# First stage: attention weights and context loaded and multiplied ahead of the second block of x

### What does this kernel compute?

```python
def _L0_attn_ref(x, q_weight, v_weight, out_w, out_b):
    q = jnp.einsum('tbm,mhd->tbhd', x, q_weight)
    squared_dist = q_sq[:, None] + q_sq[None, :] - 2.0 * jnp.einsum('tbhd,sbhd->tsbh', q, q)
    attn_weights = softmax(-squared_dist * inv_sqrt_d, axis=1)
    A = jnp.einsum('mhd,nhd->hmn', q_weight, q_weight) * inv_sqrt_d
    XA = jnp.einsum('tbm,hmn->tbhn', x, A)
    PXA = jnp.einsum('tsbh,sbhm->tbhm', attn_weights, XA)
    PXAV = jnp.einsum('tbhm,mhd->tbhd', PXA, v_weight).reshape(x.shape[0], x.shape[1], -1)
    return PXAV @ out_w.T + out_b
...
x = x + _L0_attn_ref(_layernorm(x), ...)        # the stage that the change is in
x = x + _L0_xattn_ref(_layernorm(x), ctx, ctx, Wq, bq, Wk, bk, Wv, bv, Wo, bo)
x = x + _L0_ffn_ref(_layernorm(x), Ws, bs, W1, b1, W2, b2)     # 8 experts of 256 rows each
```

### Which lines change?

The loads of the output weights, the v weights and the context go ahead of x block 1, with a semaphore for each of the two weights. TensorE's warm-up is cut from 26 products to 10; behind it come `owT`, `MT` and `ctxT`, two more warm-up products, and only then the transposes of block 0. `cols` goes ahead of the q product of block 0, and `N` ahead of the first transposes of `Wq`. DVE normalises two of the four tiles of block 1, and its row sums of block 3 are split around the differences of block 0. From `KV` 1 on, each K and V product stands one place earlier in TensorE's and ScalarE's lists, the mix transposes of block 3 stand later, and DVE's `low_parts(2)` stands before `weigh(3)`.

```diff
--- before.py
+++ after.py
@@ -227,7 +227,7 @@
 
 
         ld_x = [sem(f"ld_x{j}") for j in range(NJ)]
-        ld = {n: sem(f"ld_{n}") for n in ("cols", "ctx", "wqa", "attw", "outb", "small", "ws", "wq", "wk", "wv")}
+        ld = {n: sem(f"ld_{n}") for n in ("cols", "ctx", "wqa", "ow", "attv", "outb", "small", "ws", "wq", "wk", "wv")}
         xn3_stored = sem("xn3_stored")
         x2_stored = sem("x2_stored")
         ident_ready, mask_ready, consts_ready, ones_ready = (
@@ -339,10 +339,10 @@
 
             load_x(0)
             sp.dma_start(wqa[:], wq_s).then_inc(ld["wqa"], 16)
+            sp.dma_start(owa, ow_s).then_inc(ld["ow"], 16)
+            sp.dma_start(wva, wv_s).then_inc(ld["attv"], 16)
+            sp.dma_start(ctx_sb, ctx_rows).then_inc(ld["ctx"], 16)
             load_x(1)
-            sp.dma_start(ctx_sb, ctx_rows).then_inc(ld["ctx"], 16)
-            sp.dma_start(owa, ow_s).then_inc(ld["attw"], 16)
-            sp.dma_start(wva, wv_s).then_inc(ld["attw"], 16)
             load_x(2)
             load_x(3)
             sp.dma_start(Wq[:], chunked(A["L0_xattn_Wq"])).then_inc(ld["wq"], 16)
@@ -517,66 +517,65 @@
             act.dma_start(b1_raw[:], A["L0_ffn_b1"].rearrange("e (c p) -> (e c) p", p=P)).then_inc(ld["cols"], 16)
             act.dma_start(ws_sb[:], chunked(A["L0_ffn_Ws"])).then_inc(ld["ws"], 16)
             act.dma_start(outb_bc[:], row_broadcast(A["L0_attn_out_b"], D)).then_inc(ld["outb"], 16)
+            ps = bank_full(act, "owT")
+            a.activation(owT[:], v3(ps[:], MC), ACT.Copy).then_inc(owT_ready, 1)
             normalise(0, (0,))
             act.dma_start(bo_bc[:], row_broadcast(A["L0_xattn_bo"], D)).then_inc(ld["small"], 16)
             act.dma_start(bs_bc[:], row_broadcast(A["L0_ffn_bs"], E)).then_inc(ld["small"], 16)
             act.wait_ge(ld_x[0], 16)
-            xnT_evac(0)
             ps = bank_full(act, "ctxT")
             a.activation(ctxT[:], v3(ps[:], MC), ACT.Copy).then_inc(ctxT_ready, 1)
-            q_evac(0, 0)
-            normalise(1, (0, 1))
-            q_evac(0, 1)
-            normalise(1, (2, 3))
-            ps = bank_full(act, "owT")
-            a.activation(owT[:], v3(ps[:], MC), ACT.Copy).then_inc(owT_ready, 1)
-            squares(0)
-            xnT_evac(1)
+            xnT_evac(0)
             ps = bank_full(act, "cols")
             a.activation(WqT[:, :, D - 1], ps[:, 0:NC], ACT.Copy).then_inc(bq_placed, 1)
             a.activation(bias_cols[:], ps[:, 0:3 * NC], ACT.Copy).then_inc(cols_ready, 1)
             a.activation(b1_cols[:], ps[:, 32:32 + E * FC], ACT.Copy).then_inc(cols_ready, 1)
 
             a.activation(gate_mean[:], ps[:, P:P + E], ACT.Copy).then_inc(cols_ready, 1)
+            normalise(1, (0, 1))
+            q_evac(0, 0)
+            q_evac(0, 1)
+            xnT_evac(1)
+            squares(0)
+            ps = bank_full(act, "N")
+            a.activation(Nw[:], v3(ps[:], MC), ACT.Copy).then_inc(Nw_ready, 1)
 
             act.wait_ge(bq_placed, 1)
             act.wait_ge(cols_ready, 3)
             weights_of(0)
             normalise(2)
             q_evac(1)
-            ps = bank_full(act, "N")
-            a.activation(Nw[:], v3(ps[:], MC), ACT.Copy).then_inc(Nw_ready, 1)
-            squares(1)
             KV_evac(0)
             xnT_evac(2)
+            squares(1)
+            KV_evac(1)
             normalise(3)
             weights_of(1)
+            q_evac(2)
             xnT_evac(3)
-            q_evac(2)
             G_evac(0)
             mixT_evac(0)
             squares(2)
-            KV_evac(1)
+            KV_evac(2)
+            weights_of(2)
             G_evac(1)
-            weights_of(2)
             q_evac(3)
             mixT_evac(1)
             squares(3)
-            KV_evac(2)
-            G_evac(2)
+            KV_evac(3)
             weights_of(3)
             H_high = act_H(act)
-            KV_evac(3)
+            G_evac(2)
+            KV_evac(4)
             H_high(0)
             mixT_evac(2)
-            KV_evac(4)
             G_evac(3)
+            KV_evac(5)
             H_high(1)
-            KV_evac(5)
             G_evac(4)
-            mixT_evac(3)
             H_high(2)
             KV_evac(6)
+            mixT_evac(3)
             H_high(3)
             G_evac(5)
             H_high(4)
@@ -591,9 +590,16 @@
             v = nc.vector
 
             def statistics(j, var_ready):
-                for t in range(T):
+                row_sums(j, range(T))
+                row_variances(j, var_ready)
+
+            def row_sums(j, tiles):
+                for t in tiles:
                     ins = v.bn_stats(stats[:, t * NJ + j, :], X[:, t * NJ + j, :])
-                order(ins)
+                if T - 1 in tiles:
+                    order(ins)
+
+            def row_variances(j, var_ready):
                 for t in range(T):
                     ins = v.bn_aggr(mv[:, t * NJ + j, :], stats[:, t * NJ + j, :])
                 ins.then_inc(var_ready, 1)
@@ -670,19 +676,29 @@
 
             dve.wait_ge(ld_x[0], 16)
             statistics(0, var1_ready)
-            dve.wait_ge(powers, 1)
-            for t in range(1, T):
-                i = t * NJ
-                v.tensor_scalar(xn1[:, t], X[:, i], mv[:, i, 0:1], rstd[:, i:i + 1], ALU.subtract,
-                                ALU.mult).then_inc(xn1_ready, 1)
-            for j in range(1, NJ):
-                dve.wait_ge(ld_x[j], 16)
-                statistics(j, var1_ready)
-            differences(0)
+            def normalised(j, tiles):
+                dve.wait_ge(powers, j + 1)
+                for t in tiles:
+                    i = t * NJ + j
+                    v.tensor_scalar(xn1[:, t], X[:, i], mv[:, i, 0:1], rstd[:, i:i + 1], ALU.subtract,
+                                    ALU.mult).then_inc(xn1_ready, 1)
+
+            normalised(0, range(1, T))
+            dve.wait_ge(ld_x[1], 16)
+            statistics(1, var1_ready)
             dve.wait_ge(mask_ready, 1)
             ps = bank_full(dve, "MT")
             v.tensor_tensor(MTs[:], v3(ps[:, 0:MC * P], MC), mask16[:].unsqueeze(1).to_broadcast([P, MC, P]),
                             ALU.mult).then_inc(MT_ready, 1)
+            dve.wait_ge(ld_x[2], 16)
+            statistics(2, var1_ready)
+            dve.wait_ge(full[1], where["T01"][1] + 1)
+            normalised(1, range(2, T))
+            dve.wait_ge(ld_x[3], 16)
+            row_sums(3, range(2))
+            differences(0)
+            row_sums(3, range(2, T))
+            row_variances(3, var1_ready)
             distances(0)
             WqT_evac(0)
             weigh(0)
@@ -704,9 +720,9 @@
             distances(3)
             scale(2)
             add_residual(1)
+            low_parts(2)
             weigh(3)
             H_low = dve_H(dve)
-            low_parts(2)
             H_low(0)
             statistics2(0)
             dve.wait_ge(consts_ready, 1)
@@ -729,7 +745,7 @@
             low_parts(6)
             low_parts(7)
 
-        WARM_UP = 26
+        WARM_UP, WARM_AGAIN = 10, 2
 
         def pe_part1(pe):
             t = nc.tensor
@@ -802,9 +818,25 @@
 
             pe.wait_ge(ident_ready, 1)
 
-            for _ in range(WARM_UP):
-                t.matmul(banks[7][:, 0:P], ident[:], ident[:], start=True, stop=True)
-            xn_transpose(0)
+            def warm_up(products):
+                for _ in range(products):
+                    t.matmul(banks[7][:, 0:P], ident[:], ident[:], start=True, stop=True)
+
+            warm_up(WARM_UP)
+            pe.wait_ge(ld["ow"], 16)
+            ps = bank_free("owT")
+            for m in range(MC):
+                for k in range(MC):
+                    mm = t.transpose(ps[:, m * D + k * P:m * D + (k + 1) * P], owa[:, k, m * P:(m + 1) * P], ident[:])
+            filled(mm, "owT")
+            pe.wait_ge(ld["wqa"], 16)
+            pe.wait_ge(ld["attv"], 16)
+            ps = bank_free("MT")
+            for m in range(MC):
+                for k in range(MC):
+                    s = slice(m * P, (m + 1) * P)
+                    mm = t.matmul(ps[:, s], wva[:, k, s], wqa[:, k, s], start=k == 0, stop=k == MC - 1)
+            filled(mm, "MT")
             pe.wait_ge(ld["ctx"], 16)
             ps = bank_free("ctxT")
             for m in range(MC):
@@ -812,21 +844,8 @@
                     o = m * CB * CK + k * P
                     mm = t.transpose(ps[:, o:o + P], ctx_sb[:, k, m * P:(m + 1) * P], ident[:])
             filled(mm, "ctxT")
-            pe.wait_ge(ld["wqa"], 16)
-            q_product(0)
-            pe.wait_ge(ld["attw"], 32)
-            ps = bank_free("owT")
-            for m in range(MC):
-                for k in range(MC):
-                    mm = t.transpose(ps[:, m * D + k * P:m * D + (k + 1) * P], owa[:, k, m * P:(m + 1) * P], ident[:])
-            filled(mm, "owT")
-            ps = bank_free("MT")
-            for m in range(MC):
-                for k in range(MC):
```

(30 more changed lines are left out.)

### What did one profiled run look like?

How to read it: one execution, slowest core, us unless ns; L and a number is a source line. 1 busy time by engine, 2 the same in 40 slices (tenths; PEclk the granted TensorE clock), 3 DMA queues, 4 the chain that set the end, 5 groups by cost and what they waited for, 6 DMA issues and landing times.

```text
span 346.5 us, 6274 instructions
## 1 busy us (share of the span) xinstructions
PE 315.2 (91%) x2227; PEld 280.4 (81%) x2227; DVE 288.1 (83%) x662; ACT 190.5 (55%) x378; POOL 205.1 (59%) x261
## 2 busy tenths in 40 slices
PE   7888999998989999999999983149999999999995
PEld 7777787765679999999999982138999998999995
DVE  2889899988788988888888788678698899899973
ACT  1676765458646565566664564782317557552430
POOL 2778898752484458887788865702346516534334
PEclk9999999999999999999999998556999999999999
DMA  8970000000000406134241519301158768613222
GB/s 238 363 286 1 3 0 0 2 2 1 0 2 15 139 15 211 39 118 143 72 136 45 184 42 295 136 0 33 32 158 235 207 207 243 167 30 62 30 30 47
DMA packets 23998, 34.40 MB, mean 99 GB/s; under 512 B 1800, under 2 KB 20448, under 8 KB 23840
## 3 DMA queue, kind: packets, MB, share of 16 engines
q1 hardware_dynamic: 20112, 29.36, 26.0%
q0 software_dynamic: 3024, 4.33, 6.8%
q10 hardware_dynamic: 832, 0.32, 0.4%
HBM read 27.71 MB, written 6.29 MB: 98 GB/s over the span
## 4 chain that ended last, share of the span: by engine, by line
PE 66%; DVE 19%; POOL 6%; ACT 3%; issue 3%; DMA 1%; POOLq 0%; DVEq 0%; ACTq 0%
PE bank L986 8%; PE bank L988 8%; PE bank L987 8%; PE bank L1800 6%; PE q_banks L986 4%; PE q_banks L988 4%; PE q_banks L987 4%; PE bank L1026 4%; PE bank L1801 3%; DVE flags_all L1531 2%; PE q_banks L1650 2%; PE q_banks L751 2%; PE bank L769 2%; POOL acc L422 1%; PE bank L798 1%
## 5 line engine op out<-in xcount | busy, mean ns | idle before, releaser
L1893 POOL DMA_INDIRECT out_x<-ybuf,idx x15 | 24.9, 1663 | 40.9 <-DVE ybuf L1919 38.7
L1800 PE MATMUL bank<-W,h_hi 128*128 128x512 f32 x112 | 40.8, 405 | 0.1
L986 PE MATMUL bank<-H,PT_hi 128*128 128x256 f32 x128 | 36.5, 285 | 0.3
L1853 POOL DMA_INDIRECT xg<-xn_rows,idx x16 | 20.9, 1305 | 26.5 <-DVE idx L1952 22.5
L1188 ACT ACTIVATE prob<-prob 128x1024 f32<-128x1024 f32 x16 | 16.9, 1058 | 35.2 <-DVE prob L1368 35.2
L988 PE MATMUL bank<-H,PT_lo 128*128 128x256 f32 x128 | 36.2, 283 | 0.0
L987 PE MATMUL bank<-H,PT_hi 128*128 128x256 f32 x128 | 36.2, 283 | 0.0
L1830 ACT ACTIVATE hbuf<-bank,b_cols 128x256 f32<-128x256 f32 x32 | 13.4, 472 | 37.1 <-PE bank L988 37.1
L1801 PE MATMUL bank<-W,h_lo 128*128 128x256 f32 x112 | 31.4, 280 | 0.0
L1230 POOL TENSOR_TENSOR prob<-prob,rsum 128x1024 f32<-128x1024 f32 (+1 forms) x16 | 28.7, 1798 | 1.6 <-DVE rsum L1345 1.5
L986 PEld LDWEIGHTS bank<-H,PT_hi 128*128 128x128 f32 x128 | 24.5, 191 | 1.4 <-issue 0.7
(11 more groups left out here) (305 smaller groups left out, 1103.4 us busy)
## 6 DMA issues: line engine op xcount, KB each, us to landing
W_raw<-in_L_ffn_W SPq DMA_DIRECT2D x8, 1024.0 KB, 5.6
W_in<-in_L_ffn_W SPq DMA_DIRECT2D x8, 1024.0 KB, 6.4
X<-in_x SPq DMA_DIRECT2D x4, 512.0 KB, 6.7
xn_rows<-xn SPq DMA_DIRECT2D x16, 128.0 KB, 1.7
out_x<-X SPq DMA_DIRECT2D x4, 512.0 KB, 3.6
Wq<-in_L_xattn_Wq SPq DMA_DIRECT2D x1, 1024.0 KB, 11.2
Wk<-in_L_xattn_Wk SPq DMA_DIRECT2D x1, 1024.0 KB, 13.6
Wv<-in_L_xattn_Wv SPq DMA_DIRECT2D x1, 1024.0 KB, 14.9
```

The lines of the kernel that those rows point to most:

```text
L986: t.matmul(out_ps, hi, rhs_hi, start=first, stop=False)
L1800: t.matmul(v3(banks[6 + h][:], 2), h_hi[:, f, hs], W2[:, f, :, p], start=f == 0, stop=False)
L1853: g.indirect_dma_start(xg[:, s, h], None, xn3_dram, bass.IndirectOffsetOnAxis(ap=idx[:, e, h:h + 1], axis=0), bounds_check=last_row, oob_i ...
L1893: g.indirect_dma_start(out_flat, bass.IndirectOffsetOnAxis(ap=idx[:, e, h:h + 1], axis=0), ybuf[:, h], None, bounds_check=last_row, oob_is ...
```

### How long did it take before?

| | |
|---|---|
| time, median of 3 runs | 348.17 us (347.89 to 348.82) |
| time of the profiled execution, its span | 348.21 us, 346.5 us |
| PE busy in the span | 315.2 us (91%) |
| DVE busy | 288.1 us (83%) |
| ScalarE (ACT) busy | 190.5 us (55%) |
| GpSimd (POOL) busy | 205.1 us (59%) |
| mean granted TensorE clock | 0.961 of full speed |

### Did it help?

The kernel now needs 0.84% more time.

The changed kernel takes 351.3 us (median of 8 runs, 350.56 to 352.63) against 348.5 us for the kernel before (8 runs, 347.79 to 350.53). The ratio is 1.0084 with an interval of [1.0059, 1.0109]: 0.84% slower, where 0.45% faster was forecast. The profiled execution took 350.71 us with a span of 349.0 us, 2.5 us more than before.

What follows compares the result with a forecast made beforehand. GpSimd was taken to set the pace from 25 us, TensorE to be the bound from 57.5 to 88 us. Gains of 1.9 + 0.3 = 2.2 us, cut to about 1.6 us, gave 346.6 us, between 345.2 and 348.6.

Steps and rivals of the forecast that it cites:

- The first differences come 0.1 to 0.2 us later: Ahead of the first block: x block 1 lands near 10.2 us behind four loads, delaying DVE's first differences by 0.1 to 0.2 us.
- The mix transposes of block 0: GpSimd's pace: TensorE, freed of 2.3 us, ends a 0.46 us hold on GpSimd; with the later start 0.3 us gained.
- KV product 4, 1.9 us, leaves TensorE's full stretch: TensorE's backlog, 57.5 to 88 us: KV product 4 moves ahead of the mix transposes of block 2, gaining 1.9 us.
- the low part of G 2 ahead of the weighing of block 3: On DVE, in TensorE's full stretch: delays block 3's mix by up to 1.3 us, so about 1.6 us is counted on.
- The other side: First block 3.5 us late through x block 1 and ScalarE's q copies: net 349.5 us; slower by over 0.3% given 0.14.

### Why was the prediction wrong?

The main cause. I forecast 346.6 us, 1.6 us faster; the time went from 348.5 to 351.3 us. The change makes TensorE wait 2.11 us and 2.53 us in one piece for PSUM banks that ScalarE and DVE free, where before no wait of TensorE in this stage was longer than 0.94 us once it had begun, and behind each of the two the granted clock stood at 0.50 (1.2 GHz) for three microseconds and more. With dummy products in these two gaps, every other piece of work and its order as changed, the clock stayed at 1.00, the K product of the context behind the first gap took 1.03 us instead of 1.92 us, the scores of the cross-attention, where the stage ends, started 2.27 us earlier (88.36 instead of 90.63 us, 87.46 us before the change), and the kernel took 348.92 us. So 2.27 of the 3.17 us lost in this stage are the half clock, by one profiled execution of each kernel; the median times differ by 2.4 us. The Trainium skill, "TensorE: Matmul & The Clock Gate", Part 1: The HAM clock gate, says that the clock follows how busy TensorE has been of late and has only a full and a half ratio; its section "HAM oscillation — how this bites in real kernels" tells of a kernel whose matmuls wait for a DMA and then start slow. The trace agrees on the two ratios, 1.00 and 0.50, and on slow products behind a wait. It differs in that the first products behind the wait were not slow yet: G product 4 took 1.14 us, as before the change, and the clock fell about 1 us behind its start.

The other 0.9 us. With ScalarE's copy of the transposes of block 3 (`xnT`) put back ahead of its copy of the q product of block 2, and the second gap filled with dummy products, the scores started at 87.63 us, 0.73 us earlier than with both gaps only filled (88.36 us), and the kernel took 348.22 us, as before (ratio 0.9993 [0.9962, 1.0024]). What is then left, 0.17 us, is within what two executions differ by: x block 0 alone landed at 4.67 to 5.08 us in the eight profiled ones.

Step by step:

- *The first differences come 0.1 to 0.2 us later.* Nearly right. They started at 15.83 us instead of 16.06 us, and x block 0 had landed 0.24 us earlier in that execution: no shift of the head itself. The second block of x, which I put near 10.2 us, had landed by 9.59 us.
- *The mix transposes of block 0 (those of its result, behind GpSimd's additions) stop holding GpSimd back for 0.46 us.* Wrong. The diff swaps two items in ScalarE's list, which my description of the change left out: the q copy of block 2, which waits for the mix of block 0, now stands ahead of the `xnT` copy of block 3, which frees the banks of those transposes. TensorE idled 2.11 us for it, and GpSimd's wait grew to 0.84 us. With the two swapped back the transposes started at 34.01 instead of 35.88 us, GpSimd's wait for them was gone (its pair sums of block 1 started at 36.24 us, 37.16 us before the change), and the kernel took 349.53 us. I had freed TensorE and not checked what frees its banks.
- *KV product 4, 1.9 us, leaves TensorE's full stretch (57.5 to 88 us), and the stage ends 1.6 us earlier.* This is the term that carried the forecast, and here it was worth nothing: with the clock kept up and the first gap gone, 2.27 us of dummy products fitted ahead of G product 4 and the kernel still took 348.22 us. Before the change TensorE was 96% busy in this stretch, yet G product 4 follows a chain beside it: pair sums of block 3 on GpSimd, scaling on DVE, low part of G 3 on DVE (what is left of G chunk 3 once ScalarE's copy is taken off), banks free. Before the change the banks came free at 67.59 us and G product 4 started at 67.78 us, so less work for TensorE ahead of it could bring 0.19 us at most. In the run with the clock kept up it started at 68.06 us. The 1.9 us was also read high: from the start of KV product 4 to that of the product behind it were 1.74 us (58.49 to 60.23 us). I did note that the low part of G 2 ahead of the weighing of block 3 delays the mix, up to 1.3 us, but took it only as a discount. With `xnT` copied first, the pair sums of block 2 were 0.91 us ahead of before (47.57 against 48.48 us), and those of block 3, behind that low part, were not (59.86 against 59.80 us); through the scaling they set when G product 4 can start.
- *The other side: x block 1 lands late and makes the first block up to 3.5 us late.* The time ended on that side, but by another way. In the profiled execution of the change the first block was on time. A late first block was seen once, with the change only up to the first K and V product and its two gaps filled: the v weights landed late, TensorE did the weight products at half clock, and the first pair sums started 2 us later.
- *The clock was no term of the sum.* I read TensorE's freed time as free, and it came back as gaps, and the gaps as half clock. The change up to the first K and V product, with everything behind it in the old order, shows it too: TensorE idled 2.55 and 1.77 us around the work of 0.66 us ahead of the q product of block 2, this product then took 5.12 us instead of 3.7 us, and the kernel took 350.26 us.

What stays open: how often the early loads delay the first block, as only one execution of each of the seven kernels with these loads was profiled; and what the change up to the first K and V product costs by itself once its two gaps are filled (349.36 us, in runs from 347.34 to 350.42 us). The forward K and V order was not run with the old order ahead of it, nor with G product 3 behind the y product of block 2 as before.

### What carries over to other kernels?

Work moved ahead on the busiest engine gains only if what follows can start earlier: follow each later product to what frees its banks, on the other engines too, and read in the profile before how long they had been free when the product started (here 0.19 us). Look through the whole diff for swapped items in the other engines' lists. A high busy share shows none of this. Where moving work opens gaps on TensorE like the 2.11 and 2.53 us here, price them with the half clock behind them; a few dummy products in the gap are both the test and a remedy (here 351.3 to 348.92 us).

### What did the runs show of the hardware?

TensorE's gaps of 2.1 to 2.6 us in an otherwise full stretch were each followed by a granted clock of 0.50: in the changed kernel 2.11 us (0.50 from 37 to 40 us) and 2.53 us (71 to 74 us), with `xnT` copied first 2.56 us (0.66 on average from 68 to 73 us), with DVE's low part of G 2 late as well 2.18 us (0.58 on average from 60.2 to 64 us), and with the change only up to the first K and V product 2.55 and 1.77 us with 0.66 us of work between them (0.50 from 30 to 33 us). Shorter gaps were followed by it once: 0.88 and 1.25 us with 0.66 us of work between them, behind the short warm-up of TensorE at the start, when the weights landed late (0.54 on average from 8.46 to 11.8 us). Single gaps of up to 1.04 us (the mix transposes of block 2 with `xnT` first) were not.

The clock falls behind the wait, so the slow products are not the first ones after it. In the changed kernel the mix transposes behind the first gap started at 35.88 us and took 1.26 us, only the K product behind them 1.92 us, and the clock was 0.82 on average from 35.9 to 37 us: it fell at about 36.6 us. At the second gap G product 4 started at 69.75 us and took 1.14 us, and with 0.87 on average from 70 to 71 us the clock fell at about 70.7 us.
